# Three PSUM copies of the cross-attention items on VectorE instead of ScalarE

## The diff under test

In the four CROSS items the copies of `keep`, `turn_out` and `turn_hat` are issued by VectorE, as a copy, a copy and a two-operand scale-and-add. In the other eight items ScalarE still does them, and `turn_max` stays with ScalarE in all. Since two engines now release `ps_e` and `ps_o`, each gets a semaphore for each of the two, and a table says which semaphore and count stands for which copy. The tables for the normalisation (POSTS, HATS) keep the engines of before.

```diff
+COPIES = {
+    "keep": ("act", "act", "act", "act", "act", "act", "act", "act", "dve", "dve", "dve", "dve"),
+    "turn_max": ("act", "act", "act", "act", "act", "act", "act", "act", "act", "act", "act", "act"),
+    "turn_out": ("act", "act", "act", "act", "act", "act", "act", "act", "dve", "dve", "dve", "dve"),
+    "turn_hat": ("act", "act", "act", "act", "act", "act", "act", "act", "dve", "dve", "dve", "dve"),
+}
+
+
+def copier(kind, n):
+
+    return COPIES[kind][n] if kind in COPIES else "act"
...
+        unit_copied, keep_copied, counted = [], [], {"act": 0, "dve": 0}
+        for kind, n, _ in ORDER:
+            for _ in range(E_UNITS.get(kind, 0)):
+                counted[copier(kind, n)] += 1
+                unit_copied.append((e_done[copier(kind, n)], counted[copier(kind, n)]))
...
+        def result_ready(eng, n, k):
+
+            if k == 0 and n >= RING and (n - RING) // B == CROSS:
+                eng.wait_ge(v_full, V_AT[PLACE[("fc2", n - RING, 0)]] + 1)
+            eng.wait_ge(pv_done, pv_at(n, len(STEPS[n // B]) // 2 * (k + 1)))
...
-                if kind == "keep":
...
+                if kind == "keep" and mine:
+                    result_ready(act, n, k)
+                    act.activation(o_un[n % RING][:, k, :], ps_o[:, :], ACT.Copy).then_inc(o_copied["act"], 1)
+                if kind == "turn_out" and mine:
+                    act.activation(o_tr[b][:], src, ACT.Copy).then_inc(e_done["act"], 1)
...
                 if kind in V_UNITS:
                     dve.wait_ge(v_full, unit + 1)
                     src = ps_v[:, unit % V_RING, :]
+                mine = copier(kind, n) == "dve"
+                if kind in E_UNITS and mine:
+                    dve.wait_ge(e_full, E_AT[at] + 1)
+                    turned = ps_e[:, E_AT[at] % E_RING, 0, :]
...
+                if kind == "keep" and mine:
+                    result_ready(dve, n, k)
+                    dve.tensor_copy(o_un[n % RING][:, k, :], ps_o[:, :]).then_inc(o_copied["dve"], 1)
+                if kind == "turn_out" and mine:
+                    dve.tensor_copy(o_tr[b][:], turned).then_inc(e_done["dve"], 1)
+                if kind == "turn_hat" and mine:
+                    g, bias = LN_GB[a]
+                    dve.tensor_scalar(h_tr[b][:], turned, vec[:, g:g + 1], vec[:, bias:bias + 1], ALU.mult, ALU.add)\
+                        .then_inc(e_done["dve"], 1)
...
                 if kind == "norm":
-                    pe.wait_ge(o_copied, O_AT[PLACE[("keep", n, k)]] + 1)
+                    pe.wait_ge(*keep_copied[O_AT[PLACE[("keep", n, k)]]])
...
                 if kind == "sum":
...
-                    pe.wait_ge(e_done, E_AT[PLACE[("turn_out", n, 0)]] + 1)
+                    pe.wait_ge(*unit_copied[E_AT[PLACE[("turn_out", n, 0)]]])
```

More of the change, by code:

```diff
@@ L175, in weigher, with normaliser @@
     return WEIGHS[n][k]
+POSTS = ("dve", "dve", "dve", "dve")
+HATS = ("act", "act", "act", "act", "act", "act", "act", "act", "act", "act", "act", "act")
+def normaliser(kind, n):
+    return POSTS[n] if kind == "post_norm" else HATS[n]
+COPIES = {
[6 more added lines that the diff above has]
+    return COPIES[kind][n] if kind in COPIES else "act"
 def turner(n):
@@ L325, in build @@
         v_full, v_out = sem("v_full"), sem("v_out")
-        e_full, e_done = sem("e_full"), sem("e_done")
+        e_full, e_done = sem("e_full"), {"act": sem("e_done_act"), "dve": sem("e_done_dve")}
         e_weighted = {"pool": sem("e_weighted_pool"), "dve": sem("e_weighted_dve")}
@@ L330, in build @@
         pv_done = sem("pv_done")
-        o_copied = sem("o_copied")
+        o_copied = {"act": sem("o_copied_act"), "dve": sem("o_copied_dve")}
         dve_done = sem("dve_done")
@@ L337, in build, with normed_by @@
         var_ready, rstd_ready = sems(B, "var_ready"), sems(B, "rstd_ready")
-        hat_ready = sem("hat_ready")
+        normed = {"act": sem("normed_act"), "dve": sem("normed_dve")}
         y_stored = sem("y_stored")
+        unit_copied, keep_copied, counted = [], [], {"act": 0, "dve": 0}
[3 more added lines that the diff above has]
+                unit_copied.append((e_done[copier(kind, n)], counted[copier(kind, n)]))
+        counted = {"act": 0, "dve": 0}
+        for kind, n, _ in ORDER:
+            if kind == "keep":
+                counted[copier(kind, n)] += 1
+                keep_copied.append((o_copied[copier(kind, n)], counted[copier(kind, n)]))
+        def normed_by(engine, at):
+            kinds = ("post_norm", "hat") if engine == "act" else ("hat",)
+            return sum(kind in kinds and normaliser(kind, n) == engine for kind, n, _ in ORDER[:at + 1])
         def splits_before(at):
@@ L365, in turn_and_split @@
                 eng.wait_ge(tab_in, 16)
-                eng.wait_ge(e_done, E_AT[at] + 1)
+                eng.wait_ge(*unit_copied[E_AT[at]])
                 for term in range(2):
@@ L457, in _ @@
                 if kind == "turn_max":
-                    sp.wait_ge(e_done, E_AT[at] + 1)
+                    sp.wait_ge(*unit_copied[E_AT[at]])
                     sp.dma_start(q_st[n % Q_RING][M_ROW:M_ROW + PARTS], m_tr[n % RING][:]).then_inc(m_stacked[n % RING], 16)
@@ L528, in _ @@
                     step, u = divmod(k, 2)
-                    pool.wait_ge(e_done, E_AT[at] + 1)
+                    pool.wait_ge(*unit_copied[E_AT[at]])
                     both = e[0:SK, pv_at(n, step) % 2, 2 * u:2 * u + 2, :]
@@ L540, in _ @@
                 if kind == "stats":
-                    inverse_deviation(b, a + 1 + k if a == LAYER0 else a + 2, a != LAYER0 or k == 1)
+                    following = "post_norm" if a == LAYER0 and k == 0 else "hat"
+                    inverse_deviation(b, a + 1 + k if a == LAYER0 else a + 2, normaliser(following, n) == "act")
                 if kind == "hat":
@@ L562, in _ @@
                 a, b = n // B, n % B
-                if kind in E_UNITS and kind != "fc1":
+                mine = copier(kind, n) == "act"
+                if kind in E_UNITS and kind != "fc1" and mine:
                     act.wait_ge(e_full, E_AT[at] + 1)
@@ L568, in _ @@
                         act.wait_ge(done, count)
-                    act.activation(val[:], src, ACT.Identity, bias=vec[:, V_BQ0:V_BQ0 + 1], scale=1.0).then_inc(e_done, 1)
+                    act.activation(val[:], src, ACT.Identity, bias=vec[:, V_BQ0:V_BQ0 + 1], scale=1.0).then_inc(e_done["act"], 1)
                 if kind in ("q", "k", "kc"):
@@ L579, in _ @@
                                              bias=vec[of:of + rows_, column:column + 1], scale=1.0)
-                    ins.then_inc(e_done, 1)
+                    ins.then_inc(e_done["act"], 1)
                 if kind.endswith("_parts"):
@@ L593, in _ @@
                         elif kind == "q_parts":
-                            act.wait_ge(e_done, E_AT[PLACE[("q0", n, 0)]] + 1)
+                            act.wait_ge(*unit_copied[E_AT[PLACE[("q0", n, 0)]]])
                         else:
@@ L602, in _ @@
                             fill_next()
-                if kind == "turn_max":
-                    act.activation(m_tr[n % RING][:], ps_e16[0:PARTS * H, E_AT[at] % E_RING, 0, 0:S], ACT.Copy).then_inc(e_done, 1)
+                if kind == "turn_max" and mine:
+                    act.activation(m_tr[n % RING][:], ps_e16[0:PARTS * H, E_AT[at] % E_RING, 0, 0:S], ACT.Copy).then_inc(e_done["act"], 1)
                 if kind == "exp":
@@ L615, in _ @@
                     act.activation(e[0:keys, place % 2, 2 * u:2 * u + 2, 0:cols], ps_e[0:keys, E_AT[at] % E_RING, :, 0:cols],
-                                   ACT.Exp).then_inc(e_done, 1)
-                if kind == "keep":
[L618 to L625, removed]
+                                   ACT.Exp).then_inc(e_done["act"], 1)
+                if kind == "keep" and mine:
[3 more added lines that the diff above has]
+                    act.activation(o_tr[b][:], src, ACT.Copy).then_inc(e_done["act"], 1)
+                if kind in ("post_norm", "hat") and normaliser(kind, n) == "act":
+                    act.wait_ge(rstd_ready[b], 1 if kind == "post_norm" else a + 2)
                     for t in range(T):
@@ L628, in _ @@
                                              bias=offset[b][:, t:t + 1], scale=rstd[b][:, t:t + 1])
-                    ins.then_inc(hat_ready, 1)
-                if kind == "turn_hat":
+                    ins.then_inc(normed["act"], 1)
+                if kind == "turn_hat" and mine:
                     g, bias = LN_GB[a]
                     act.activation(h_tr[b][:], src, ACT.Identity, bias=vec[:, bias:bias + 1], scale=vec[:, g:g + 1])\
-                        .then_inc(e_done, 1)
+                        .then_inc(e_done["act"], 1)
                 if kind == "fc1":
@@ L701, in _ @@
                     src = ps_v[:, unit % V_RING, :]
+                mine = copier(kind, n) == "dve"
+                if kind in E_UNITS and mine:
```

(33 more changed lines are left out.)

## What the kernel has to compute

```python
def _forward(x, y, ...):                       # second layer; x is the result of the first
    h = _ln(x, ln1_g, ln1_b)
    q, k, v = (h @ sa_wq + sa_bq) * scale, h @ sa_wk + sa_bk, h @ sa_wv + sa_bv   # split in heads
    q, k = _apply_rope(q, cos, sin), _apply_rope(k, cos, sin)
    x = x + (_attn(q, k, v, causal=True) @ sa_wo + sa_bo)
    h = _ln(x, ln2_g, ln2_b)
    q, k, v = (h @ ca_wq + ca_bq) * scale, y @ ca_wk + ca_bk, y @ ca_wv + ca_bv   # y is the context
    q, k = _apply_rope(q, cos, sin), _apply_rope(k, cos, sin)
    x = x + (_attn(q, k, v, causal=False) @ ca_wo + ca_bo)
    h = _ln(x, ln3_g, ln3_b)
    return x + (gelu(h @ fc1_w + fc1_b) @ fc2_w + fc2_b)
```

## Where the time went without the edit

| | |
|---|---|
| time, median of 3 runs | 448.86 us (447.75 to 450.48) |
| the profiled execution's own time | 447.64 us |
| its span in the trace | 445.9 us |
| busy, whole span: TensorE / VectorE / ScalarE / GpSimd | 364.5 / 283.4 / 287.6 / 202.6 us |
| busy, 345 to 446 us: TensorE / VectorE / ScalarE | 82.7 / 37.2 / 67.0 us |
| busy, 345 to 390 us: TensorE / VectorE / ScalarE | 39.1 / 25.6 / 35.3 us |
| granted TensorE clock, mean | 0.969 |

### Profiler output for the unedited kernel

The page is one execution under the profiler, slowest core; times in us unless marked ns, Lnnn a source line. Parts: engine busy times, 40 slices in busy tenths (PEclk is TensorE's granted clock), DMA queues, the critical chain, the costliest instruction groups (busy, mean ns, idle before and its releaser), DMA issues.

```text
span 445.9 us, 7831 instructions
## 1 busy us (share of the span) xinstructions
PE 364.5 (82%) x2864; PEld 189.7 (43%) x2864; DVE 283.4 (64%) x651; ACT 287.6 (65%) x427; POOL 202.6 (45%) x259
## 2 busy tenths in 40 slices
PE   4077988587777879998999979998889789988776
PEld 2044444152333444543445524554435345533554
DVE  3175888999789989972598428875246670730320
ACT  6882654564653446688857746668988888586452
POOL 8212645723869837482755343527531270110220
PEclk9996999898999989999999989999999999996999
DMA  6364522032021202101310121201202121000001
GB/s 196 110 203 122 191 97 73 7 106 91 27 92 50 72 4 71 39 2 47 123 49 2 47 65 44 70 17 46 68 16 90 40 82 42 29 4 1 24 1 48
DMA packets 36738, 27.97 MB, mean 63 GB/s; under 512 B 12495, under 2 KB 35727, under 8 KB 36444
## 3 DMA queue, kind: packets, MB, share of 16 engines
q1 hardware_dynamic: 36700, 27.47, 20.7%
HBM read 5.53 MB, written 1.05 MB: 15 GB/s over the span
## 4 chain that ended last, share of the span: by engine, by line
PE 40%; ACT 21%; DVE 17%; POOL 7%; issue 6%; DMA 5%; SPq 3%; ACTq 0%; DVEq 0%; POOLq 0%
PE ps_o L916 10%; ACT e L615 8%; PE ps_v L855 7%; PE ps_e L881 6%; DVE negm L742 5%; DVE e L715 4%; ACT rot L578 4%; SPq L429 3%; DMA q_flat<-m_tr 3%; PE ps_v L949 3%; PE ps_e L890 2%; PE ps_v L930 2%; PE ps_e L941 2%; PE ps_v L861 2%; ACT hat L627 2%
## 5 line engine op out<-in xcount | busy, mean ns | idle before, releaser
L615 ACT ACTIVATE e<-ps_e 77x1024 f32<-77x1024 f32 (+2 forms) x192 | 147.6, 805 | 67.6 <-PE ps_e L881 25.7
L742 DVE TENSOR_REDUCE negm<-ps_v 128x6 f32<-128x462 f32 (+5 forms) x272 | 154.6, 615 | 50.5 <-PE ps_v L855 27.3
L916 PE MATMUL ps_o<-e,v_st 128*32 128x512 f32 (+3 forms) x768 | 84.5, 513 | 5.8 <-DVE e L715 3.3
L855 PE MATMUL ps_v<-k_flat,q_flat 125*128 125x512 bf16 (+3 forms) x256 | 60.8, 309 | 10.3 <-DVE negm L742 5.9
L538 POOL TENSOR_SCALAR_AFFINE_SELECT e<-e 128x256 f32<-128x256 f32 x96 | 38.9, 413 | 46.8 <-ACT e L615 45.8
L881 PE MATMUL ps_e<-q_flat,k_flat 128*128 128x512 bf16 (+3 forms) x256 | 54.5, 302 | 4.7 <-ACT e L615 1.7
L505 POOL TENSOR_TENSOR rstd<-var,minus_half 128x4 f32<-128x4 f32 x16 | 19.2, 1200 | 69.9 <-DVE var L677 69.5
L531 POOL TENSOR_TENSOR e<-e,weight_t 77x1024 f32<-77x1024 f32 x15 | 37.3, 2494 | 27.5 <-ACT e L615 27.5
L368 POOL TENSOR_TENSOR rot<-rot,tab 128x512 f32<-128x512 f32 (+1 forms) x24 | 26.5, 1124 | 40.0 <-ACT rot L578 40.0
L861 PE MATMUL ps_v<-causal,ident 128*128 128x128 bf16 (+2 forms) x176 | 43.9, 250 | 0.0
L855 PEld LDWEIGHTS ps_v<-k_flat,q_flat 125*128 125x128 bf16 x256 | 22.8, 100 | 43.3 <-DVE negm L742 24.5
(11 more groups left out here) (117 smaller groups left out, 536.1 us busy)
## 6 DMA issues: line engine op xcount, KB each, us to landing
q_flat<-q SPq DMA_DIRECT2D x108, 128.0 KB
k_flat<-k SPq DMA_DIRECT2D x36, 128.0 KB
kc_flat<-kc SPq DMA_DIRECT2D x72, 19.2 KB
w<-in_weights SPq DMA_DIRECT2D x1, 1088.0 KB, 5.2
h_tr<-in_x_t SPq DMA_DIRECT2D x4, 256.0 KB, 3.2
resb<-in_x SPq DMA_DIRECT2D x4, 256.0 KB, 5.1
tab<-in_rope SPq DMA_DIRECT2D x1, 1024.0 KB, 7.8
out<-res SPq DMA_DIRECT2D x4, 256.0 KB, 2.3
```

What stands on the lines that cost most here:

```text
L615: act.activation(e[0:keys, place % 2, 2 * u:2 * u + 2, 0:cols], ps_e[0:keys, E_AT[at] % E_RING, :, 0:cols], ACT.Exp).then_inc(e_done, 1)
L742: dve.tensor_reduce(negm[n % RING][:, t, h:h + heads], src[:, 0:heads * keys].rearrange("p (h k) -> p h k", h=heads), AX_X, ALU.max, negat ...
L855: ins = pe.matmul(dst[:, m * keys:(m + 1) * keys], queries[0:M_ROW, h + m, t * P:(t + 1) * P], rhs, start=(m == 0 and a != LAYER0), stop=( ...
L916: ins = pe.matmul(ps_o[32 * j:32 * j + 32, S - cols:S], v_st[n % RING][:, at_v:at_v + 32], e[:, place % 2, j, 0:cols], start=first, stop=l ...
```

## A guess before measuring

The prediction took TensorE as busiest (82.7 of the last 101 us), running in fixed order and stopped by late copies from ScalarE. It summed 448.9 - 2.5 - 0.5 + 0.7 = 446.6 us, 8 times in 10 between 443.5 and 450.0.

## Measured

Change in run time: +0.64%.

The changed kernel takes 452.05 us (median of 20 runs, 449.51 to 456.99), the kernel before 448.94 us (20 runs, 446.95 to 451.58). The ratio is 1.0064, with a 95% interval of 1.0044 to 1.0084: it is slower by 0.6%.

What follows compares the result with a forecast made beforehand.

Steps and rivals of the forecast that it cites:

- half of TensorE's waits for the copies: Ahead of the PV result's turns (3.9 us) and the output projection (1.0 us): about half given back, 2.5 us.
- The freed ScalarE time: From 345 us to the end: 16 copies leave ScalarE, 10.2 us together, so copies no longer stand behind exponentials.
- The half microsecond of the first chain piece: PV copy in the chain directly ahead of a normalisation on ScalarE, where no TensorE wait stands: 0.5 us gained.
- The one new queue, 0.7 us near 415 us: PV copy and feed-forward addition, both released at 415.08, follow each other on VectorE; TensorE gets the copy 0.69 us later.
- The price on VectorE: The 16 moved copies on VectorE: 0.69 us each from its nearest whole-bank reads, about 11 us; none becomes cheaper.
- The strongest way to the other side: 345 to 390 us: copies queue behind row maxima or delay them 0.69 us; 5 of 16 give 452.4; slower >0.5%: 0.16.

## Review

### Why the prediction was wrong

The prediction was 446.6 us, a gain of 0.5%, in a range of 443.5 to 450.0 us; measured were 452.05 against 448.94 us. The main cause of the loss is the place of the moved copies in VectorE's fixed order of steps. At two places a copy of the PV result (attention weights times values) stands behind the addition of a feed-forward result, which waits for TensorE, and at one place the splitting of the last item's row maxima stands behind two moved copies that wait for TensorE. With all sixteen copies on VectorE and only these three places put in another order, the kernel took 449.43 us, 1.0009 of the time before (0.9973 to 1.0046); with only the four copies concerned on VectorE (the second PV copies of items 9 and 10, the first of item 11, the turned normalised rows of item 9) it took 450.83 us, 1.0062 (1.0038 to 1.0087).

- **The step that failed: half of TensorE's waits for the copies, 2.5 us, would be given back.** It took about half of TensorE's waits ahead of the turns (transpositions) of the PV result (3.9 us) and of the output projection (1.0 us) for time spent in ScalarE's queue. They became 6.7 and 1.5 us. Of the 3.9 us, 1.0 us was for copies of the SELF items, which did not move. The other 2.9 us were four waits of 0.81, 0.90, 0.39 and 0.81 us, and most of such a wait is the copy's own length (0.59 us of the 0.81 us ahead of item 8's first turn), which is no shorter on VectorE: 0.686 us. Even with the three places put in another order, the four waits were 3.9 us. With the four harmful copies back on ScalarE, twelve copies on VectorE gave 1.0011 of the time before (0.9982 to 1.0039), where no copy on VectorE, with the same semaphores, gave 1.0013 (0.9985 to 1.0042). TensorE's waits for the copies from 337 us to the end, before (with 0.48 us for a SELF copy) and with the three places in another order (total us, times, longest):

```profile
PE ps_v L809 <- ACT o_un L621: 3.4, 5, 0.9
```

```profile
PE ps_v L879 <- DVE o_un L760: 3.9, 4, 1.6
```

- **The freed ScalarE time turned into idle time.** The prediction read ScalarE's 67 busy us of the last 101 as a queue that would shorten. But its exponentials waited for TensorE already, and with 10 us of copies gone they wait longer (part of the growth is the loss itself). ScalarE's waits from 337 us to the end, before and then after (what it waited for: total us, times, longest):

```profile
ACT e L615 <- PE ps_e L890: 12.4, 11, 2.9
```

```profile
ACT e L662 <- PE ps_e L955: 19.7, 12, 6.0
```

- **The half microsecond of the first chain piece.** The prediction took off 0.48 us, the part of a PV copy that stood in the chain on ScalarE, since the normalisation behind it would start earlier and no wait of TensorE stood there. One did, 0.81 us for this very copy, and it was among the 3.9 us already. The gain does not come: item 8's first PV copy stands behind a step of item 10's keys on VectorE, and TensorE waits 1.63 us for it where it waited 0.81 us. These are TensorE's rows, before and after:

```profile
347.64 0.63 PE L809 MATMUL ps_v<-ident,o_un 128*128 128x128 f32 x4 [0.81 <-ACT o_un L621]
```

```profile
351.15 0.63 PE L874 MATMUL ps_v<-ident,o_un 128*128 128x128 f32 x4 [1.63 <-DVE o_un L755]
```

- **The one new queue, 0.7 us near 415 us.** The prediction set a single new queue against the gain: the first PV copy of item 11, behind the addition of item 9's feed-forward result. Its mechanism was right and its size near: on VectorE the copy starts 0.60 us after the addition (421.13 against 420.53), and TensorE waits 0.58 us for it. But there are three such places, with about 2.9 us together. The same pair of steps occurs for item 8's result and item 9's copy, where the wait is 1.47 us, about 0.6 us more than the 0.84 us for a DMA that it hides. In the trace before, that copy lay off the chain of waits, inside TensorE's feed-forward work, since no step ahead of it in ScalarE's order waited for the end of that work; VectorE's order makes it wait for just that. The third and largest, 1.67 us, is the splitting of item 11's maxima behind two moved copies. Looking only at pieces of the chain hid it.
- **The price on VectorE.** Taken as 0.69 us for each copy from an addition of the same shape; measured 0.686 us for the plain copy and 0.802 us for the scaled one. That the copies are dearer is not what cost the time: with the three places put in another order they are just as dear, and the time is that of before within 1.0009 (0.9973 to 1.0046).
- **The strongest way to the other side** was priced at 452.4 us, and 452.05 us came, but by another route. It had copies queue behind row maxima, or delay the next maximum by 0.69 us, on 5 of 16 occasions. What happened is that VectorE stood idle in a wait for TensorE at a copy or an addition, with ready work behind it. VectorE's busy share was no guide to that: it is 37 of the last 101 us. Nor were the 57% from 345 to 390 us all row maxima, as the prediction had it: the reductions are 13.1 of the 25.6 busy us.

The Trainium skill, "PSUM — Partial Sum Buffer", section "Engine vs sequencer instructions", says that the queues of ScalarE, VectorE and GpSimd are strictly first in, first out. The traces agree: the splitting of the maxima, ready since 395.56 us (394.55 + 1.01), began at 399.60 us, right behind the copies that stood ahead of it.

The kernel before and the changed one were profiled with spans of 445.9 and 451.8 us. Of these 5.9 us, 2.7 lie ahead of the first moved copy. The kernel with every copy on ScalarE was 2.0 us late there at 1.0013 of the time before, and that with the four copies back 4.2 us late at 1.0011; the early lag differs from trace to trace and is no part of what the moved copies do.

### What to carry to other kernels

When a step moves to another engine, walk the new engine's program around it: write down what stands ahead of the step and what waits behind it, and what each of them waits for. A step that waits for TensorE, put ahead of one that is ready, costs the ready one the whole wait; a busy share does not show that. Also look at steps that were off the chain before only because nothing ahead of them on the old engine had to wait, and if the move is wanted, move the new engine's order with it.

### What the runs showed that was not expected

Moving twelve copies, 7.7 us of ScalarE's work (nine at 0.59 and three at 0.778 us), from an engine that is busy for two thirds of the last stretch to one busy for a third of it changed the time by nothing that can be measured. What cost the time that can be measured was the order in which TensorE's steps find their inputs ready. Three new waits of TensorE, 1.67 us for the split maxima, 1.47 and 0.58 us for two PV copies, stand against a loss of 3.3 us from the last turn ahead of the moved copies to the end. They do not simply add up: the one of 1.47 us hides a wait of 0.84 us that TensorE had before, for a DMA.
